# An order of its own for the pipeline fill: taps in front of the diagonal pass, the first inverse in two slots

## What was changed

The slots of the fill but the last (-10 to -2) walk a list of their own, `FILL_SLOT`. In it tap t0 stands in front of the diagonal pass's operations, the matmul of dk in front of the tile's projection p0, and ln, dexp and qn stand behind silu. The diagonal pass is spread otherwise over the slots (`GROUP_FIRST`): ab, dg a slot later, ntd a slot later. Pieces 0 to 5 of the first inverse stand together at the end of slot -4, pieces 6 to 10 at the start of slot -3, and xt at the start of slot -2. The first projection waits for two of the four evictions of the normalized input instead of four, and its second half for all four. Slots from -1 on keep `SLOT`, `INV_AT` and `GROUP_AT`.

```diff
-INV_FIRST = {3: {"va": 0, "vb": 1, "vc": 2}, 4: {"va": 3, "vb": 4, "vc": 5}, 5: {"va": 6, "vb": 7, "vc": 8}, 6: {"v0": 9, "va": 10}}
+INV_FIRST = {4: {"vz": range(0, 6)}, 5: {"vy": range(6, 11)}}
 GROUP_AT = {1: ("dk", "dm", "ln", "ab", "dg"), 2: ("dexp", "ntd"), 3: ("qn",), 6: ("xt",)}
+GROUP_FIRST = {1: ("dk", "dm", "ln"), 2: ("ab", "dg", "dexp"), 3: ("qn", "ntd"), 6: ("xt",)}
...
+FILL_SLOT = ["A.xt", "A.vy", "A.t0", "A.ab", "A.ntd", "A.dg", "A.tr0", "A.t1", "A.dk", "A.p0", "A.tr1", "A.t2", "A.dm", "A.p1", "A.silu", "A.ln", "A.dexp",
+             "A.qn", "A.vz"]
...
-    for step in SLOT:
+    for step in SLOT if s >= -1 else FILL_SLOT:
...
             pieces = (INV_FIRST if n == 1 else INV_AT).get(c, {})
-            if name in pieces:
-                yield "inv", (n, pieces[name])
-            elif name in GROUP_AT.get(c, ()):
+            for piece in pieces.get(name, ()):
+                yield "inv", (n, piece)
+            if name in (GROUP_FIRST if n == 1 else GROUP_AT).get(c, ()):
                 yield name, (n, 0)
...
             turn()
-            pe.wait_ge(s_pro["hT"], 4)
+            pe.wait_ge(s_pro["hT"], 2)
...
                     if hf == 0:
                         pe.wait_ge(s_w[t], 16 * n)
+                    elif a == CT:
+                        pe.wait_ge(s_pro["hT"], 4)
                     pe.wait_ge(proj_taken, 2 * a + hf - (a <= 2 * CT))
```

More of the change, by code:

```diff
@@ L49 @@
 INV_CUTS = (0, 4, 7, 10, 12, 14, 16, 18, 21, 24, 27, 31)
-INV_AT = {2: {"vc": 0}, 3: {"va": 1, "vb": 2, "vc": 3}, 4: {"va": 4, "vb": 5, "vc": 6}, 5: {"va": 7, "vb": 8, "vc": 9}, 6: {"v0": 10}}
-INV_FIRST = {3: {"va": 0, "vb": 1, "vc": 2}, 4: {"va": 3, "vb": 4, "vc": 5}, 5: {"va": 6, "vb": 7, "vc": 8}, 6: {"v0": 9, "va": 10}}
+INV_AT = {2: {"vc": (0,)}, 3: {"va": (1,), "vb": (2,), "vc": (3,)}, 4: {"va": (4,), "vb": (5,), "vc": (6,)},
+          5: {"va": (7,), "vb": (8,), "vc": (9,)}, 6: {"v0": (10,)}}
+INV_FIRST = {4: {"vz": range(0, 6)}, 5: {"vy": range(6, 11)}}
 GROUP_AT = {1: ("dk", "dm", "ln", "ab", "dg"), 2: ("dexp", "ntd"), 3: ("qn",), 6: ("xt",)}
+GROUP_FIRST = {1: ("dk", "dm", "ln"), 2: ("ab", "dg", "dexp"), 3: ("qn", "ntd"), 6: ("xt",)}
 SLOT = ["J.expand", "C.ks", "J.gate", "F.a", "A.p0", "A.dk", "C.og", "F.x", "A.t0", "C.y", "A.dexp", "J.mask", "F.ha", "J.kq", "F.b", "C.ot", "C.o",
```

## What the kernel has to compute

```python
h = _layernorm(x) * (1 + ca) + sa
qkv = h @ W_qkv.T
qkv = silu(conv_general_dilated(qkv^T, conv_w, depthwise, K=4, causal))
...
M = where(slow, einsum('bhnik,bhnjk->bhnij', k_beta, k) * decay, 0)
Ainv = solve_triangular(eye + M, eye, lower=True)
v_t = Ainv @ v_beta
k_cum = Ainv @ (k_beta * exp(g))
state, outs = lax.scan(step, state0, chunks)
out = rmsnorm_gated(core, z, norm_weight) @ W_out.T
```

## Baseline

| what | value |
|---|---|
| time, median of 3 runs | 1315.6 us (1312.89 to 1328.97) |
| profiled execution, its own time | 1316.21 us |
| its span | 1314.4 us |
| PE busy over the span | 1186.5 us (90%) |
| DVE busy | 954.3 us (73%) |
| ACT busy | 918.7 us (70%) |
| 80 to 90 us: PE, DVE, ACT busy of 10 us, granted TensorE clock | 5.48, 9.86, 6.33 us, 0.80 |
| 90 to 100 us: the same | 4.94, 9.93, 3.12 us, 0.84 |
| 100 to 110 us: the same | 3.87, 7.48, 5.24 us, 0.67 |

### One profiled run, no edit

How to read it: one execution, slowest core, us unless ns; L and a number is a source line. 1 busy time by engine, 2 the same in 40 slices (tenths; PEclk the granted TensorE clock), 3 DMA queues, 4 the chain that set the end, 5 groups by cost and what they waited for, 6 DMA issues and landing times.

```text
span 1314.4 us, 27265 instructions
## 1 busy us (share of the span) xinstructions
PE 1186.5 (90%) x9582; PEld 826.8 (63%) x9646; DVE 954.3 (73%) x2589; ACT 918.7 (70%) x2371; POOL 376.4 (29%) x283
## 2 busy tenths in 40 slices
PE   5766999999989999999999999999999998789899
PEld 4334666666666656666666666666666666667677
DVE  5685689757995689658984799568976798586442
ACT  4757777877777867878777787887787877543321
POOL 0002233332233323333333233322333333433200
PEclk9877999999999999999999999999999999999999
DMA  4114010401004010401023100401040101500000
GB/s 146 33 40 89 9 37 10 88 27 41 9 17 80 25 41 9 86 26 41 9 61 54 27 19 9 90 26 41 5 86 18 33 1 44 153 1 1 9 9 17
DMA packets 131112, 51.58 MB, mean 39 GB/s; under 512 B 103297, under 2 KB 123585, under 8 KB 130977
## 3 DMA queue, kind: packets, MB, share of 16 engines
q1 hardware_dynamic: 130976, 49.83, 16.7%
HBM read 35.99 MB, written 13.83 MB: 38 GB/s over the span
## 4 chain that ended last, share of the span: by engine, by line
issue 37%; PE 31%; DVE 13%; POOL 11%; ACT 6%; DMA 1%; SPq 0%; ACTq 0%; DVEq 0%; POOLq 0%
PE p L665 4%; PE l L514 4%; POOL xt L909 4%; POOL qe L916 4%; PE gb_ps L588 3%; POOL xm L909 3%; DVE acc L1060 2%; DVE prod L1111 2%; PE l L463 2%; DVE xu L1115 2%; PE p L633 2%; PE l L477 1%; PE o_ps L643 1%; PE o_ps L642 1%; PE p L650 1%
## 5 line engine op out<-in xcount | busy, mean ns | idle before, releaser
L920 POOL TENSOR_TENSOR rho<-msq,half 128x4 f32<-128x4 f32 x64 | 65.2, 1019 | 765.8 <-DVE msq L1159 765.8
L1060 DVE SCALAR_TENSOR_TENSOR acc<-raw,cw,acc 128x1024 f32<-128x1024 f32 x192 | 249.2, 1299 | 6.2 <-ACT acc L765 4.1
L514 PE MATMUL l<-hT,wp 128*128 128x512 f32 x476 | 230.2, 607 | 20.3 <-ACT acc L765 14.1
L514 PEld LDWEIGHTS l<-hT,wp 128*128 128x128 f32 x476 | 86.8, 194 | 86.9 <-issue 78.8
L665 PE MATMUL p<-wo,ogT 128*128 128x256 f32 x512 | 130.1, 398 | 0.0
L588 PE MATMUL gb_ps<-wz,hT 128*128 128x512 f32 x256 | 127.0, 618 | 0.0
L909 POOL TENSOR_TENSOR xt<-xtc,cst 128x512 f32<-128x512 f32 x64 | 121.4, 1897 | 0.0
L783 ACT ACTIVATE v<-tr,kabs 128x128 f32<-128x128 f32 x244 | 69.7, 372 | 58.0 <-PE tr L525 58.0
L916 POOL TENSOR_TENSOR qe<-kq,qe 128x512 f32<-128x512 f32 x64 | 100.9, 1577 | 21.6 <-ACT qe L821 21.6
L909 POOL TENSOR_TENSOR xm<-xc,cst 128x512 f32<-128x512 f32 x64 | 81.6, 1275 | 84.8 <-DMA xc<-x_scratch 77.9
L1111 DVE TENSOR_TENSOR prod<-blk,xu 128x126 f32<-128x126 f32 (+35 forms) x488 | 100.1, 246 | 7.6 <-DMA blk<-nt_scratch 4.1
(11 more groups left out here) (234 smaller groups left out, 2566.9 us busy)
## 6 DMA issues: line engine op xcount, KB each, us to landing
wp<-wqkvT SPq DMA_DIRECT2D x64, 128.0 KB, 2.2
wz<-wzT SPq DMA_DIRECT2D x8, 512.0 KB, 4.6
nt_scratch<-xtu SPq DMA_DIRECT2D x8, 512.0 KB, 5.0
blk<-nt_scratch SPq DMA_DIRECT2D x8, 512.0 KB, 3.2
wo<-woutT SPq DMA_DIRECT2D x8, 512.0 KB, 3.5
x_scratch<-xu SPq DMA_DIRECT2D x8, 384.0 KB, 4.9
xt_scratch<-xtu SPq DMA_DIRECT2D x8, 384.0 KB, 5.3
xc<-x_scratch SPq DMA_DIRECT2D x8, 384.0 KB, 4.5
```

The lines of the kernel that those rows point to most:

```text
L514: m = pe.matmul(proj_bank(a, hf)[:, :], wp[:, kt, t, :], hT[:, kt, hf * 512:hf * 512 + 512], start=(kt == 0), stop=(kt == KT - 1))
L1060: dve.scalar_tensor_tensor(out=acc[:, a % 2, :], in0=raw[:, a % 2, k:k + S], scalar=cw[:, col, k:k + 1], in1=acc[:, a % 2, :], op0=ALU.mul ...
```

## Measured

Slower: a run takes 0.53% more time than it did.

The changed kernel takes 1326.42 us (median of 22 runs, 1321.0 to 1332.3) against 1317.61 us of the kernel before in the same series: a ratio of 1.0053, 95% interval 1.0034 to 1.0072. It is slower, by about 7 us by this ratio (0.0053 x 1317.6); the two medians lie 8.8 us apart. The span of the profiled execution went from 1314.4 to 1321.3 us, with the same work done: VectorE was busy 954.3 us before and 954.6 us after. So the loss is waiting, and the fill shows where.

A forecast was written before the change was run, and what follows sets the result against it. VectorE and the chain from the diagonal pass through the first inverse and both round trips to the first chunk bound the kernel before the chunk stream; 5.1 + 3 = about 8 us gain gives 1307.5 us, range 1301 to 1313 us.

The forecast's parts named there:

- the start of the inverse I leave where it is: Fill, VectorE: the inverse's start stays unchanged, with the exponential about a microsecond later and up to 1.6 us off the chain's head.
- about a microsecond: Fill, ScalarE: how much later the exponential comes for standing behind a silu.
- Four more taps in the two waits, 5.1 us: Fill, VectorE: four more taps run in the waits for exponential and reload, 4 x 1.28 = 5.1 us.
- The taps delay the end of the inverse by 11.5 us: Fill, VectorE: nine taps between the inverse's pieces delay its end at 106.2 us, 9 x 1.28 = 11.5 us.
- Another 2 to 4 us, since the copy and the round trip lie under taps: From the fill's taps to the first chunk's product at 116.7 us: another 2 to 4 us should go.
- The head of the chain, "up to 1.6 us": First projection needs half the normalized input, taking up to two evictions of 0.79 us, 1.6 us, out.
- The chunk stream keeps its length: After the fill: the chunk stream keeps its order, so the gain of about 8 us should reach the end.
- The way named for the other side, 1319 us: TensorE returns at the lower clock and the exponential moves the inverse back 5 us or more; no chance of its own.

## Looking back

### Why the prediction was wrong

The forecast was 1307.5 us, 8 us faster; the kernel became about 7 us slower (ratio 1.0053).

**The main cause.** In the new list of the fill the transposes of a tile stand in front of the projection of a later tile, on TensorE and on ScalarE. The transposes wait for a silu, which stands behind the taps of its tile and the evictions of the tile after it, and the projection, which could run, stands behind the transposes. With the projection put back in front of them (and so, in one slot, of the dk matmul), the changed kernel went from 1.0053 to 0.9970 of the time before (interval 0.9944 to 0.9996); with the transposes' order alone put into the kernel before, it became slower by 0.79% (interval 0.48 to 1.10%), TensorE stood 5.54 us in front of the first transposes as in the change, and the way from the fill's first step to the first chunk's product grew from 90.6 to 97.6 us (the fill's first step is the gate bias on VectorE; the way is taken from it since the input's loads land at slightly other times in every execution). The swap was made on both engines at once, as in the change; the 5.54 us are TensorE's, and no run parts the two. The forecast gave it no term: it counted what moves on VectorE, and the exponential on ScalarE, and left the transposes' new place, which the diff shows, out of the sum.

**The step that failed first: "the start of the inverse I leave where it is".** The forecast let four more taps run in front of the inverse at no cost to its start. The start moved from 71.8 to 83.7 us, and by 13.2 us as taken from the fill's first step. VectorE's waits on that way, added up from the trace, grew from 15.0 to 22.7 us, which is most of the 9.7 us by which the fill grew; the four taps are about 5 us more. Two parts were isolated: the transposes' order (6.3 us when put back in the changed kernel, 7.1 us when added to the one before, from the fill's first step to the inverse) and ScalarE's order. For the latter the forecast had put "about a microsecond" for the exponential behind a silu. In the trace the logarithm began 5.7 us and the exponential 11.7 us after its input (0.03 and 5.3 us before), since on an engine that works its list in order they wait for everything ahead of them: evictions that wait for TensorE, silus, and table loads of 1.28 us at each turn from silu to logarithm or exponential. With both steps put ahead of these, nothing else changed, the way to the inverse became 3.7 us shorter and the time 1.0018 of that before. The Trainium skill, "Perfetto Trace Analysis", section "Tensor Engine Instruction (MATMUL, LD_WEIGHTS)", calls the execution queues of ScalarE and VectorE strictly first in, first out; this trace agrees, an exponential whose input was there waited 11.7 us.

The rest of the later start, 4.5 us with both orders put right (50.1 against 45.6 us), is no loss: VectorE's waits on the way to the inverse are then 14.0 us, 1.0 less than before, and the four taps' work, 4 x 1.28 us, makes up the difference. From the inverse's start to the last tap it comes back, 31.1 us instead of 35.7. That the taps stand in front of the diagonal pass's operations has no run of its own; in the trace with both orders put right a finished exponential waits 6.2 us for VectorE (59.9 to 66.06), behind three taps, one of which waits 4.3 us for its eviction.

**"Four more taps in the two waits, 5.1 us".** These are VectorE's waits in front of the inverse, for the exponential and for the reload. Wrong even without the delay. With the unbroken inverse alone in the old list, one more tap ran in the wait for the reload, then VectorE stood 1.84 and 2.56 us for ScalarE, the second time for the sixth tile's eviction; three more taps followed, and the inverse began 5.2 us later than before. The waits weren't filled because the projected and evicted tile that those taps need was not there yet; VectorE's waits in front of the inverse moved and did not shrink (15.2 us against 15.0).

**"The taps delay the end of the inverse by 11.5 us".** Right as a size: without taps, inverse and modulation ran 23.3 us (83.73 to 107.07) instead of 34.5 (71.81 to 106.32). But it was the wrong thing to price. From the inverse's start on, what ends the fill is VectorE's work in sum: with three taps cut by 1.06 us each in the kernel before, the stretch from the inverse's start to the last tap shrank by 3.2 us, one to one; with the order of inverse and taps changed alone, the last tap ended at 108.06 against 107.52 us and the time was 1.0018 (0.9988 to 1.0048).

**"Another 2 to 4 us, since the copy and the round trip lie under taps".** The forecast meant the transposed copy of the inverse and its way back through HBM. With the transposes' order put right it was 0.8 us: 8.4 us from the last tap to the first chunk's product instead of 9.2. ScalarE's evictions, silus and exponentials of the last tiles wait for those taps, so they came behind them in a row; in the change as it was the stretch grew to 10.3 us.

**The head of the chain, "up to 1.6 us".** Waiting for two evictions instead of four took the 0.87 us gap in front of the first projection away, about half of it.

**What was right.** The chunk stream keeps its length (1196.2 and 1197.7 us), so what the fill loses arrives at the end, nearly whole. The way named for the other side, 1319 us, had the inverse 5 us or more late in it, which came true, but from the exponential behind the silu, which is the smaller part (3.7 us of fill when put right, against 8.2 for the transposes). It also had TensorE's clock after an unbroken inverse, and that did not count: with the unbroken inverse alone TensorE was idle and at 0.60 of full speed from 90 to 100 us, and the first product didn't move.

**What stays open.** With the transposes' order put right the kernel measured 0.9970 and with both orders 0.9957 (interval 0.9926 to 0.9988), 4.0 and 5.7 us under the time before, while their way to the first chunk's product is 1.5 us longer and 1.0 us shorter than before. The gap at the head of the chain accounts for 0.9 us of either difference. The other 4 us or so show in no row of the fill, the intervals are 0.5 to 0.6% wide, and no run here settles whether these 4 us are real.

### What to carry to other kernels

When one list orders the steps of several engines, read a new order once for each engine: for every step that moved ahead, ask what it waits for, and what that could run already now stands behind it. A step that feeds the next stage of a two-deep pipeline (here the projection) belongs in front of a step that waits for the last stage to come round (here the transposes behind silu). Putting one engine's work in another order gained nothing here where that engine's sum ends the stage; only filling its waits does, and a wait can be filled only with work whose input is there.

### What the runs showed of the hardware

A table load of ScalarE took 1.28 us, and the operation behind it began at once (71.46 + 1.28 = 72.74, the exponential at 72.75); the load itself began 0.02 us after the silu. The Trainium skill, "ScalarE: Activation LUTs", section "What ACT_TABLE_LOAD costs", gives about 1283 ns for the load, which agrees, and about 1380 ns of drain for each switch, which doesn't show between these rows. The same page of the Trainium skill, section "Table sets: the hidden batching unit", has the logarithm and the exponential in one set and counts one load for the two in a row; in this kernel the exponential right behind the logarithm (line 811 behind line 809) loads a table of its own, 1.28 us at 59.47 us, so this trace does not agree.
